# A small attention and mixture-of-experts kernel: longer warm-up, reordered queues around the key products, last down product in column halves

**Profile.** How to read it: one execution, slowest core, us unless ns; L and a number is a source line. 1 busy time by engine, 2 the same in 40 slices (tenths; PEclk the granted TensorE clock), 3 DMA queues, 4 the chain that set the end, 5 groups by cost and what they waited for, 6 DMA issues and landing times.

```text
span 169.3 us, 3666 instructions; the slowest of 8 cores (167.4 to 169.3 us)
## 1 busy us (share of the span) xinstructions
PE 155.3 (92%) x1151; PEld 134.2 (79%) x1151; DVE 91.2 (54%) x218; ACT 80.3 (47%) x198; POOL 63.5 (37%) x88
## 2 busy tenths in 40 slices
PE   2699969999999968989999999999999999999982
PEld 1257736568888967548999999999999999999960
DVE  0266196576326547882656534768366263653542
ACT  3066166356631467677462526454563446543300
POOL 1011046789711134394032055425534455245000
PEclk9999999999999999999999999999999999999998
DMA  4989857930078995000009789999989996870001
GB/s 100 243 244 208 270 178 229 286 133 2 4 221 257 335 263 136 4 2 0 2 4 308 243 294 348 312 292 303 337 309 277 265 317 203 307 328 8 0 0 56
DMA packets 6578, 32.28 MB, mean 191 GB/s; under 512 B 736, under 2 KB 3392, under 8 KB 4384
## 3 DMA queue, kind: packets, MB, share of 16 engines
q1 hardware_dynamic: 6272, 31.53, 59.5%
q10 hardware_dynamic: 288, 0.52, 0.9%
HBM read 31.82 MB, written 0.23 MB: 189 GB/s over the span
## 4 chain that ended last, share of the span: by engine, by line
PE 79%; DMA 11%; DVE 5%; issue 2%; ACT 1%; DVEq 0%; ACTq 0%; SPq 0%
PE banks L493 34%; PE banks L310 7%; PE banks L311 6%; PE banks L312 6%; DMA se_in<-in_slot_embeds 5%; PE banks L534 4%; DMA Wq_s<-in_Wq 4%; PE banks L448 3%; PE banks L403 3%; PE banks L476 3%; PE banks L416 3%; PE banks L370 3%; DMA ctxT<-in_ctxT 2%; PE banks L427 2%; PE banks L395 1%
## 5 line engine op out<-in xcount | busy, mean ns | idle before, releaser
L493 PE MATMUL banks<-slots,weights_raw 128*128 128x128 f32 x512 | 60.0, 275 | 0.3 <-issue 0.3
L493 PEld LDWEIGHTS banks<-slots,weights_raw 128*128 128x128 f32 x512 | 59.1, 192 | 1.3 <-issue 0.9
L1194 POOL TENSOR_TENSOR down_halves<-weights_raw,down_halves 128x512 fp32r<-128x512 f32 x30 | 37.6, 1275 | 50.5 <-ACT down_halves L642 50.5
L1004 DVE SCALAR_TENSOR_TENSOR hidden<-banks,col_in,gate 128x128 f32<-128x128 f32 x64 | 18.0, 345 | 24.7 <-PE banks L493 24.7
L728 ACT ACTIVATE gate<-banks,col_in 128x128 f32<-128x128 f32 x64 | 18.4, 368 | 13.1 <-PE banks L493 13.1
L642 ACT ACTIVATE hidden_hi<-hidden 128x512 fp32r<-128x512 f32 x15 | 9.4, 630 | 29.0 <-DVE hidden L1004 29.0
L310 PE MATMUL banks<-down_halves,hidden_hi 128*128 128x256 f32 x60 | 18.2, 303 | 0.0
L312 PE MATMUL banks<-down_halves,hidden_lo 128*128 128x256 f32 x60 | 16.9, 282 | 0.0
L311 PE MATMUL banks<-down_halves,hidden_hi 128*128 128x256 f32 x60 | 16.9, 282 | 0.0
L825 DVE TENSOR_TENSOR hidden_lo<-hidden,hidden_hi 128x512 fp32r<-128x512 f32 x15 | 10.4, 692 | 10.0 <-ACT hidden_hi L642 9.9
L642 ACT ACTIVATE down_halves<-weights_raw 128x1024 fp32r<-128x1024 f32 x15 | 15.7, 1044 | 0.0
(11 more groups left out here) (116 smaller groups left out, 218.7 us busy)
## 6 DMA issues: line engine op xcount, KB each, us to landing
weights_raw<-in_experts SPq DMA_DIRECT2D x16, 1536.0 KB, 9.8
bd_row<-in_bd SPq DMA_DIRECT2D x16, 128.0 KB, 10.3
se_in<-in_slot_embeds SPq DMA_DIRECT2D x1, 1024.0 KB, 8.8
w_raw<-in_Wk ACTq DMA_DIRECT2D x2, 256.0 KB, 4.7
Wq_s<-in_Wq SPq DMA_DIRECT2D x1, 512.0 KB, 6.6
w_raw<-in_Wv SPq DMA_DIRECT2D x1, 512.0 KB, 6.1
Wo_s<-in_Wo SPq DMA_DIRECT2D x1, 512.0 KB, 9.1
ctxT<-in_ctxT SPq DMA_DIRECT2D x2, 188.0 KB, 4.6
```

The source lines that it names most:

```text
L493: mm = pe.matmul(dst[:, f * R:f * R + R], wraw[:, e % RING, first:first + P], expert_slots(c, e), start=c == 0, stop=c == DC - 1)
L1004: done = dve.scalar_tensor_tensor(out=hid[:, e % 2, f, :], in0=bank(GATE_UP_BANKS[UP])[:, f * R:f * R + R], scalar=bias_of(e, UP, f), in1= ...
L1194: done = pool.tensor_tensor(wd[:, e % DOWN_RING, 1, part], source, raw(wd[:, e % DOWN_RING, 0, part]), ALU.subtract)
```

**Old kernel.**

- time, median of 3 runs: 171.19 us (170.73 to 172.54)
- the profiled execution, time: 170.84 us
- its span, slowest core: 169.3 us (cores 167.4 to 169.3)
- TensorE matmuls busy: 155.3 us, 92% of the span, 1151 instructions
- VectorE, ScalarE, GpSimd busy: 91.2, 80.3, 63.5 us
- chain that ended last: TensorE 79%, DMA 11%, VectorE 5%
- chain, embeddings' DMA and Wq's DMA: 5% and 4%
- TensorE waits: Wk's DMA, move of a key block, x2T: 2.6, 1.5, 1.3 us

**Task.**

```python
# B = 2 images per core; x: 112 tokens, context: 375 tokens, width 256
def xattn(x, context):                      # 8 heads of 64
    q, k, v = x @ Wq, context @ Wk, context @ Wv
    attn = softmax(q @ k.T / 8)             # per head
    return (attn @ v) @ Wo + bo

def soft_moe(x):                            # 16 experts, 64 slots each
    x = layernorm(x) * norm_g + norm_b
    se = (layernorm(slot_embeds) * slot_g + slot_b) * scale
    logits = x @ se.T
    slots = softmax(logits, over tokens).T @ x
    eout = (gelu(slots @ Wg + bg) * (slots @ Wu + bu)) @ Wd + bd
    return softmax(logits, over slots) @ eout

x = x + xattn(layernorm(x), context)
out = x + soft_moe(layernorm(x))
```

**Patch.**

- `warm_up` transposes the identity 18 times in place of 3. The semaphore that it raises for the DMA queue still follows the third.
- All four blocks of image 0's keys take their first half before any takes its second; the four blocks then hold the four banks 4 to 7. Both query products follow, and the later products come in a new order, with the turns, the banks and the tables of movers drawn up anew.
- ScalarE moves key blocks 1 to 3 of image 0 and VectorE block 0. The low parts of image 1's context and of Wv are computed on GpSimd instead of VectorE. VectorE takes the first maximum ahead of the first embedding statistics. The lowering of the first expert's down weights stands ahead of the last normalisation on GpSimd.
- Some steps of the routing stage swap places (not shown), and three moves change their engine.
- The last expert's down product, its bias addition and the combine products that read it are cut into two halves of the 256 columns; the second half is written to the other down bank.

Left out of the diff: the tables, the routing stage, and `columns_of(half)`, which is the slice of 128 columns.

```diff
@@ -525,6 +528,27 @@
                 mm = pe.matmul(bank(SUMS_BANK, N)[:, 2 * b:2 * b + 2], comb_part[:, b, :], ones[:], start=True, stop=True)
             mm.then_inc(s_tot_t, 1)
+        def down_last(half):
+
+            e = E - 1
+            pe.wait_ge(s_hid, E)
+            if half == 1:
+                for b in range(B):
+                    pe.wait_ge(s_eo[b], e)
+            for f in range(FC):
+                first = 2 * PIECE + f * D + half * (D // 2)
+                mm = pe.matmul(bank(DOWN_BANKS[1 - half])[:, 0:D // 2], hid[:, e % 2, f, :],
+                               wraw[:, e % RING, first:first + D // 2], start=f == 0, stop=f == FC - 1)
+            mm.then_inc(s_dn_t, 1)
+
+        def combine_last(b, half):
+            pe.wait_ge(s_eo[b], E + half)
+            k, cut = EP - 1, columns_of(half)
+            mm = pe.matmul(bank(OUT_BANKS[b], N)[:, cut], cmb[:, b, k, :], eo[:, b, k % 2, cut],
+                           start=False, stop=half == 1)
+            if half == 1:
+                mm.then_inc(s_cb[b], 1)
+
         def combine(b, k):
             pe.wait_ge(s_eo[b], 2 * k + 2)
             if k == 0:
@@ -534,57 +558,57 @@
-        warm_up(3)
+        warm_up(18)
         first_keys(0, 0)
         first_keys(0, 1)
+        first_keys(0, 2)
+        first_keys(0, 3)
         first_keys(1, 0)
         first_keys(1, 1)
-        first_keys(0, 2)
-        first_keys(0, 3)
-        transpose_x()
         first_keys(1, 2)
         first_keys(1, 3)
+        transpose_x()
         project_q(0)
-        project_k(2)
+        project_q(1)
         scores(0, 0)
+        project_k(0)
+        project_k(3)
         scores(0, 1)
-        project_k(1)
-        project_q(1)
-        project_k(0)
+        project_v(1, 0)
         scores(0, 2)
-        project_v(1, 1)
+        project_v(0, 1)
+        project_v(1, 2)
         scores(0, 3)
         project_v(0, 2)
-        project_v(1, 2)
+        transpose_probs(0, 2)
         scores(1, 0)
-        project_k(3)
+        transpose_probs(0, 1)
+        project_k(1)
+        project_k(2)
+        transpose_probs(0, 0)
         scores(1, 1)
-        transpose_probs(0, 0)
-        transpose_probs(0, 1)
-        transpose_probs(0, 2)
-        project_v(0, 1)
         scores(1, 2)
+        transpose_probs(0, 4)
+        transpose_probs(0, 5)
+        project_v(1, 1)
+        project_v(0, 0)
         scores(1, 3)
-        project_v(1, 0)
-        transpose_probs(0, 5)
-        project_v(0, 0)
+        transpose_probs(0, 3)
         transpose_probs(1, 1)
+        transpose_probs(1, 2)
         transpose_probs(1, 0)
-        transpose_probs(1, 2)
         attend_values(0, 0)
-        transpose_probs(0, 3)
-        transpose_probs(0, 4)
+        attend_values(0, 1)
+        project_out(0, 0)
+        attend_values(1, 0)
+        transpose_probs(1, 5)
+        transpose_probs(1, 3)
+        transpose_probs(1, 4)
+        project_out(0, 1)
+        project_out(1, 0)
+        attend_values(1, 1)
+        transpose_embeddings(0)
         transpose_embeddings(1)
-        project_out(0, 0)
-        attend_values(0, 1)
-        transpose_probs(1, 4)
-        transpose_probs(1, 3)
-        project_out(0, 1)
-        transpose_probs(1, 5)
-        transpose_embeddings(0)
-        attend_values(1, 0)
-        attend_values(1, 1)
-        project_out(1, 0)
         project_out(1, 1)
         transpose_x2(0)
         transpose_embeddings(2)
...
@@ -632,9 +656,11 @@
             if e % 2 == 1:
                 for b in range(B):
                     combine(b, (e - 3) // 2)
-        down(E - 1)
-        for b in range(B):
-            combine(b, EP - 1)
+        for half in range(2):
+            down_last(half)
+        for half in range(2):
+            for b in range(B):
+                combine_last(b, half)
     @block.scalar
     def _(act):
@@ -751,37 +777,36 @@
-        move_keys(0, 0)
         move_keys(0, 1)
+        move_keys(0, 2)
+        move_keys(0, 3)
+        move_x()
         context_hi(1)
-        move_x()
         weight_hi(WV)
-        move_keys(0, 3)
         move_queries(0)
-        move_keys(1, 2)
+        move_queries(1)
         exps(0, 0)
-        move_queries(1)
+        move_keys(1, 3)
+        move_values(1, 0)
         exps(0, 1)
-        move_keys(1, 0)
-        move_values(1, 1)
+        move_values(0, 1)
         exps(0, 2)
+        move_values(1, 2)
+        move_values(0, 2)
         exps(0, 3)
-        move_keys(1, 3)
         exps(1, 0)
+        move_probs(0, 0)
         exps(1, 1)
-        move_values(0, 1)
         exps(1, 2)
-        move_probs(0, 5)
-        exps(1, 3)
-        move_probs(1, 0)
-        move_probs(1, 1)
         down_hi(0)
         move_probs(0, 3)
+        move_probs(1, 1)
+        exps(1, 3)
+        move_attended(1, 0)
+        move_probs(1, 4)
+        move_attended(1, 1)
+        move_embeddings(0)
         move_embeddings(1)
-        move_attended(0, 1)
-        move_probs(1, 4)
-        move_probs(1, 5)
-        move_attended(1, 1)
         move_x2(0)
         move_embeddings(2)
         move_embeddings(3)
@@ -1018,50 +1042,58 @@
                 dve.tensor_tensor(eo_at(e, b), bank(DOWN_BANKS[e % 2])[rows_of(b), 0:D], bd_row[rows_of(b), e % RING, :],
                                   ALU.add).then_inc(s_eo[b], 1)
+        def outputs_last(half):
+            e, cut = E - 1, columns_of(half)
+            dve.wait_ge(s_dn_t, E + half)
+            dve.wait_ge(s_bd_row[e % RING], 16 * (e // RING + 1))
+            for b in range(B):
+                need(dve, s_cb[b], e // 2 - 1)
+                dve.tensor_tensor(eo_at(e, b)[:, cut], bank(DOWN_BANKS[1 - half])[rows_of(b), 0:D // 2],
+                                  bd_row[rows_of(b), e % RING, cut], ALU.add).then_inc(s_eo[b], 1)
+
         ones_row()
         statistics_x()
         context_lo(0)
+        move_keys(0, 0)
+        norm_x()
         weight_lo(WK)
-        norm_x()
-        context_lo(1)
-        move_keys(0, 2)
-        weight_lo(WV)
+        pair_max(0, 0)
         embedding_statistics(0)
-        pair_max(0, 0)
+        move_keys(1, 0)
         embedding_statistics(2)
-        move_keys(1, 1)
+        pair_inv(0, 0)
         pair_max(0, 1)
         embedding_statistics(4)
-        pair_inv(0, 0)
+        pair_max(0, 2)
         embedding_statistics(6)
-        pair_max(0, 2)
+        pair_inv(0, 1)
         embedding_variance()
         pair_max(0, 3)
-        move_values(0, 2)
-        pair_inv(0, 1)
-        move_values(1, 2)
+        pair_inv(0, 2)
+        move_probs(0, 2)
         pair_max(1, 0)
-        pair_inv(0, 2)
+        move_probs(0, 1)
         pair_inv(0, 3)
+        move_keys(1, 1)
+        move_keys(1, 2)
+        pair_inv(1, 0)
         pair_max(1, 1)
-        move_probs(0, 1)
-        pair_inv(1, 0)
-        move_probs(0, 2)
-        move_probs(0, 0)
+        pair_max(1, 2)
+        move_probs(0, 5)
+        move_probs(0, 4)
         pair_inv(1, 1)
-        pair_max(1, 2)
+        move_values(1, 1)
+        move_values(0, 0)
+        pair_inv(1, 2)
         pair_max(1, 3)
-        move_values(1, 0)
-        pair_inv(1, 2)
-        move_values(0, 0)
+        move_probs(1, 2)
+        move_probs(1, 0)
+        move_attended(0, 0)
         pair_inv(1, 3)
-        move_probs(1, 2)
-        move_attended(0, 0)
-        move_probs(0, 4)
+        move_attended(0, 1)
+        move_probs(1, 5)
         move_probs(1, 3)
         residual(0)
-        move_embeddings(0)
-        move_attended(1, 0)
         scale_residual(0)
         routing_input(0)
         residual(1)
@@ -1197,28 +1231,30 @@
         one_over_std_x()
         scale_gain()
+        context_lo(1)
+        weight_lo(WV)
+        normalise_probs(0, 0)
         residual_input()
-        normalise_probs(0, 0)
+        normalise_probs(0, 1)
         embedding_scale()
-        normalise_probs(0, 1)
+        normalise_probs(0, 2)
         norm_embeddings(0)
-        normalise_probs(0, 2)
+        normalise_probs(0, 3)
+        normalise_probs(1, 0)
         norm_embeddings(2)
-        normalise_probs(1, 0)
-        normalise_probs(0, 3)
         norm_embeddings(4)
+        norm_embeddings(6)
         normalise_probs(1, 1)
-        norm_embeddings(6)
         normalise_probs(1, 2)
+        down_lo(0)
         normalise_probs(1, 3)
-        down_lo(0)
         one_over_std(0)
         one_over_std(1)
         normalise_dispatch(0, 0)
         normalise_dispatch(0, 1)
         normalise_dispatch(1, 0)
+        normalise_dispatch(1, 1)
         down_lo(1)
-        normalise_dispatch(1, 1)
         down_lo(2)
         down_lo(3)
         for e in range(4, E - 1):
```

More of the change, by code:

```diff
@@ L244, in eo_at, with columns_of @@
         return eo[rows_of(e % 2), b, e // 2 % 2, :]
+    def columns_of(half):
+        return slice(half * (D // 2), half * (D // 2) + D // 2)
     def by_expert(ap):
@@ L608, in _ @@
         gather_slots(1, 1)
+        transpose_dispatch(1, 1)
         spread_rowmax(1)
```

(28 more changed lines are left out.)

**Forecast.** TensorE was taken to bound the kernel, waiting almost never from 23.35 us to about 55 us, so opening savings pass through: 171.2 - 3.4 (opening) - 0.4 (end) = 167.4 us, range 165.3 to 169.8 us.

**After the run.** Run time went up by 11.5%.

The kernel after takes 191.1 us (median of 6 executions, 190.47 to 191.6), the kernel before 171.03 us in the same rounds. The ratio is 1.115 (95% interval 1.109 to 1.122): slower by 20 us, where 167.4 us was forecast.

A forecast was written before the change was run, and what follows sets the result against it.

The forecast's parts named there:

- The way to the other side: Attention stage: second maximum behind embedding statistics, early expert weights delaying embeddings by 3 us; 172 us, chance of slower 0.04.
- The opening, 3.4 us: Attention stage's start: 1.3 us from earlier keys and first scores, about 2.1 us from removing TensorE's idle around 18 to 23 us.
- the forecast 3.8 us: Whole kernel: the total saving forecast, 3.4 us at the attention stage's start and 0.4 us at the last down product.
- Clock at the start: Image 0's key products: 18 transpositions cost about 0.5 us, four early products take 1.44 us instead of 2.85 us.
- The wait that the prediction kept for the query products: Queries' move stays behind the lowering of Wv, starting at 14.58 us; first scores near 16.3 us against 17.6.
- GpSimd: Attention stage: two subtractions moved there take near 2 and 2.5 us; last probabilities still ready some 3 us before needed.
- The end, 0.4 us: Last down product in halves: first half's addition hides behind the second product, less two more small products; 0.4 us saved.

**Why the prediction was wrong.**

**The main cause.** The change brings pairs of cores to a granted clock of 0.81, from about 10.6 to 171.7 us of a span of 188. In one execution of the changed kernel cores 0, 1, 4 and 5 took 188.2 to 188.6 us at a mean clock of 0.84, while cores 2, 3, 6 and 7 took 164.8 to 167.6 us at 0.997 or above; 32 gate and up products took 4.27 us at the low clock and 3.57 us at the full one. What brings it is TensorE's opening: 18 transpositions, and behind them all 16 products that make the keys of image 0, near 6 us and on most cores at the full pace. The kernel before with this opening and nothing else of the change took 193.3 us (192.0 to 194.4), with a pair low in 5 of 5 executions; the kernel before itself, on the same chip, took 171.85 us with none in 13. Putting a pause of 2 us or more between the transpositions and the key products of the changed kernel, on that chip too, gave 173.06 us with none in 10. On another chip, without the whole change beside them, the longer warm-up alone took 171.46 us with none in 10, and the rest of the change with a short warm-up 170.7 us with 2 in 10.

**The step that failed.** The prediction put its sum, 167.4 us, on the premise that from 23.35 us on TensorE waits almost never, "so whatever the opening saves should pass through", and it read the granted clock of 1.00 in the profile before as a given. It priced the longer warm-up as 0.5 us of time and a gain in pace, and had no term for a fall of the granted clock. The runs showed one to 0.81 for some 161 us, which made core 0 23.4 us longer than core 2 in the same execution. The way to the other side that it named, statistics and expert weights that starve the scores (172 us), did not occur: on core 2 the first maximum ran at 16.61 us and the statistics of the embeddings began at 17.47 us, against 19.41 us on that core before, since the embeddings were there.

**The opening, 3.4 us.** This saving was right in mechanism, and near in size on cores whose data come early. Pairing cores by when their first key product starts: core 6 after (5.81 us) spans 165.0 us; cores 0 and 6 before (5.36 and 5.47 us) span 169.3 and 168.0 us, so it is 3.0 to 4.3 us less, the end's saving included. But core 3 after (7.53 us) spans 166.8 us and core 2 before (7.52 us) 168.6 us, 1.8 us less. The kernel before absorbs late data in part: it idles 1.50 us near 22 us on core 0 and not at all there on core 2. The slowest core sets the time, and that is a late one. So even where the clock held on all cores, the kernel seems to gain less than the forecast 3.8 us: the one such execution took 169.93 us beside a median of 171.85 us, and with the warm-up cut to 3 transpositions the rest of the change gave 0.4% (0.0 to 0.8%).

**Clock at the start.** That a longer warm-up makes the early key products quick came true on most cores: they ran at 0.36 us each on core 0 and 0.33 us on core 2 instead of 0.71 us for the first four. On core 7 TensorE idled for 1.08 us behind the warm-up and the sixteen took 6.94 us. Until the clock fell, the profile grants 1.00 in all of these: that column does not show the slow start (1.2 GHz by the pace), only the durations do. It does show 0.50 in some later stretches, as on core 4 with the longer warm-up alone, from 9 to 11.5 us. The wait that the prediction kept for the query products was also met: the first scores start at 15.6 us on core 2 and 16.1 us on core 6, where 16.3 us was expected.

**GpSimd.** It ran the two subtractions moved to it in 1.77 and 2.39 us, as priced, and no wait for the last probabilities stands among TensorE's on the undisturbed cores.

**The end, 0.4 us.** This was forecast for cutting the last down product into halves. From the last combine product of the expert loop to the end, 6.94 us before and 6.66 us after on core 2: 0.28 us. The first half's addition hides, but the down product took 1.95 instead of 1.89 us and four more combine products stand behind it.

**The level of the low clock.** The clock fell to 0.81 some 9 us after core 0's first transposition and 4.8 us after its first key product. The Trainium skill, page "TensorE: Matmul & The Clock Gate", section "Seeing it yourself", tells of a peak-current limiter that takes a die to 13/16 of the clock "within about 5–20 µs of a third core on that die starting dense matmuls". The level agrees with the 0.81 measured here, and the delay does if the transpositions count as a start. Two things differ, and the measurement decides. In the profiled execution not a whole die fell but one pair of each. And the kernel before, whose TensorE is busy for 91 or 92% of the span on each of the eight cores, kept a mean clock of 0.987 or above on every core in 50 of the 51 executions that list it. The page's budget of 1.95 GHz for dense products on all cores fits the low cores alone.

**What stays open.** That current is what the limit answers to was not measured. Nor is it settled why the same products bring the fall near 6 us (15 of 24 pairs with the change, 10 of 20 with its opening alone) and hardly when they start near 9 us behind 48 transpositions (3 of 40, in a series without the change itself), and never in 40 pairs with a pause of 2 us or more: that run changed the pause, the start and on some cores the pace together. The new order of the key products was never run alone with the short warm-up, and the longer warm-up alone only in a series without the change, so how the two parts share the cause is not shown. In the profiled executions both cores of a low pair had begun their key products by 6.7 us, and a pair with one core at 7.1 us or later was spared; but some pairs with both early were spared as well, and in one low pair core 4 stood idle for 2.37 us around 10.7 us, just when its clock fell, so that is a tendency of few traces. The count of the changed kernel also differs between series: 15 of 24 pairs in the first, 5 of 16 in the second.

**What to carry to other kernels.**

Look at the granted clock of every core before reading anything else; here the slowest core's page, but for its clock row, shows only an evenly longer TensorE and no new wait. The longer warm-up alone cost nothing, and the rest of the change with a short warm-up lost 12% in 2 executions of 10; together they lost it in 9 of 10, since a clock lost in the first eleven microseconds stayed low for about 160. So time such parts together, on all cores, over many executions, and count those that fall. If the clock falls, try a pause of some 2 us behind the warm-up: with it the changed kernel took 173.06 us here, 1% more than the kernel before, instead of 190.56 us.

**What was not expected of the hardware.**

- The low clock stayed at 0.81 for nearly the same time in every low core looked at, although the load changed: 10.6 to 171.7 us on core 0 and 10.4 to 171.5 us on core 1 of the changed kernel, 11.4 to about 170 us on core 0 with the opening alone. Whether it would end by itself in a longer kernel was not tested. It came back with TensorE still fully busy on the gate and up products.
- The dense products of the expert loop (TensorE busy for 80.00 us of 80 to 160 us, at a granted clock of 1.00, on cores 0 and 2 of the kernel before) did not bring the clock down there; what decided lay in the first 11 to 12 us.
- Cores fell in neighbouring pairs, never one alone: in all 40 low pairs of the changed kernels above both cores were near 0.84. One core's clock fell while it stood idle and its neighbour worked.
